# Output transposes of every second slot by DMA instead of TensorE, with the value bias taken through the output row

### What is the reference?

```python
# 16 heads of 64; Wq, Wk, Wv are 256 x 1024, Wo is 1024 x 256
def xattn(q, k, v):                      # q = layernorm(x), k = v = ctx
    qh = (q @ Wq + bq).reshape(b, n_q, H, D)
    kh = (k @ Wk + bk).reshape(b, n_k, H, D)
    vh = (v @ Wv + bv).reshape(b, n_k, H, D)
    scores = jnp.einsum('bnhd,bmhd->bhnm', qh, kh)
    scores = jnp.where(causal, -jnp.inf, scores)
    att = jax.nn.softmax(scores / np.sqrt(D), axis=-1)
    return jnp.einsum('bhnm,bmhd->bnhd', att, vh).reshape(b, n_q, H * D) @ Wo + bo
x = x + xattn(layernorm(x), ctx, ctx)
# ffn: x and h fake-quantised to 8 bits by their largest element, weights by row
x = x + down(silu(gate(xq)) * up(xq))    # 256 -> 704 -> 256
```

### Which lines change?

The outputs of the odd slots except the last (15 of 32) are no longer turned by TensorE. ScalarE copies `o` to f16, GpSimd subtracts that copy from `o` for the low part, and one DMA transpose per slot turns both parts from SBUF into `oT`. The value bias of the odd slots is left out of `oT`; five f32 matmuls in step 3 put its product with `Wo` and `bo` into one row block, which is added to x. The split of the weights is divided anew: GpSimd takes over `Wk` low of chunk 0 and all of `Wk` 1, `Wv` 1 and `Wk` 2 ahead of the first slot. The input of the next pair is normalised and split at other steps, and goes by two DMA transposes rather than one; `xT` and `cT` have room for two pairs. The steps of loads and of other preparation change as the tables show.

```diff
-        xT = sb("xT", [P, PAIRS, 2, KT, PT], f16, attn)
-        cT = sb("cT", [P, PAIRS, 2, KT, 2, P], f16, attn)
-        x16 = sb("x16", [P, 2, KT, TP, P], f16, attn)
+        xT = sb("xT", [P, 2, 2, 2, KT, 2 * P], f16, attn)
+        cT = sb("cT", [P, 2, 2, KT, 2, P], f16, attn)
+        x16 = sb("x16", [P, 2, 2, KT, 2, P], f16, attn)
...
         o = sb("o", [P, 4, 2, D], f32, attn)
-        oT = [sb(f"oT_{part}", [P, SLOTS, PT], f16, attn) for part in ("hi", "lo")]
+        o16 = sb("o16", [P, 2, 2, QT, 2, D], f16, attn)
+        oT_all = sb("oT_all", [P, SLOTS, 2, PT], f16, attn)
+        oT = [oT_all[:, :, a, :] for a in range(2)]
+        bv_wide = spare[:, 0, :, :].rearrange("p a (s c) -> p (a s) c", c=P)
...
+        o_view = o[:, :, :, :].rearrange("p (t b) h d -> p b t h d", b=2)
+
+        def by_dma(n):
+
+            return n % 2 == 1 and n < NSLOT - 1
+
+        def n_by_dma(n):
+
+            return sum(by_dma(i) for i in range(n + 1))
+
+        def n_by_pe(n):
+
+            return n + 1 - n_by_dma(n)
+
         def turned_view(n):
 
...
-        CTX_STEPS = {8 * p: p + 1 for p in range(PAIRS - 1)}
-        C_STEPS = {8 * p + 3: p + 1 for p in range(PAIRS - 1)}
-        XHI_STEPS = {8 * p + 2 + i: (p + 1, i) for p in range(PAIRS - 1) for i in range(2)}
-        XLO_STEPS = {8 * p + 3 + i: (p + 1, i) for p in range(PAIRS - 1) for i in range(2)}
-        W_STEPS = {-3: 1, -1: 2, 1: 3}
-        WQ_STEPS = {-2: 1, 0: 2, 2: 3}
+        CTX_STEPS = {0: 1, 5: 2, 12: 3}
+        C_STEPS = {2: 1, 10: 2, 17: 3}
+        XHI_STEPS = {1: (1, 0), 2: (1, 1), 8: (2, 0), 9: (2, 1), 14: (3, 0), 15: (3, 1)}
+        XLO_STEPS = {2: (1, 0), 3: (1, 1), 9: (2, 0), 10: (2, 1), 15: (3, 0), 16: (3, 1)}
+        W_STEPS = {-5: (("Wk", 0), ("Wv", 0), ("Wq", 0)), -2: (("Wq", 1),), -1: (("Wv", 2),), 0: (("Wq", 2),),
+                   1: (("Wk", 3), ("Wv", 3)), 2: (("Wq", 3),)}
+        LOW_STEPS = {-1: ("Wq", 1), 0: ("Wv", 2), 1: ("Wq", 2), 2: ("Wv", 3), 3: ("Wq", 3)}
         WO_STEPS = {3: 0, 6: 1}
-        CLIP_STEP = 8
-        STATS_STEPS = {0: 1, 5: 2, 8: 3}
-        LN1_STEPS = {8 * p + 1 + i: (p + 1, i) for p in range(PAIRS - 1) for i in range(2)}
+        WOLO_STEPS = {4: 0, 5: 1, 7: 2, 8: 3}
+        CLIP_STEP = 28
+        STATS_STEPS = {-1: 1, 5: 2, 11: 3}
+        LN1_STEPS = {0: (1, 0), 1: (1, 1), 7: (2, 0), 8: (2, 1), 13: (3, 0), 14: (3, 1)}
...
+        X_STEPS = {1: 2, 6: 3}
...
         PEAK_STEPS = {23: 0, 26: 1}
-        XB_STEPS = {5: (0, 0), 7: (0, 1), 8: (1, 0), 13: (1, 1), 18: (2, 0), 20: (2, 1), 21: (3, 0), 25: (3, 1)}
...
         WMAX_STEPS = {14: (0, 0, 3), 15: (0, 3, 6), 16: (1, 0, 3), 17: (1, 3, 6), 19: (2, 0, 2)}
...
+        LOAD_STEPS = {4: (0, 0), 7: (0, 1), 8: (1, 0), 11: (1, 1), 13: (2, 0), 14: (2, 1)}
         STEPS = range(-3, NSLOT + 1)
...
                         .then_inc(w_in[c] if c else w_first[n], 16)
-                if c == 1:
+                if c == 2:
                     sp.dma_start(x_sb[:, TP:2 * TP, :], x_v[:, TP:2 * TP, :]).then_inc(x_in[1], 16)
-                if c == 2:
-                    sp.dma_start(Wo_f[:, :, :], Wo.rearrange("(j p) n -> p j n", p=P)).then_inc(wo_in, 16)
+            sp.dma_start(Wo_f[:, :, :], Wo.rearrange("(j p) n -> p j n", p=P)).then_inc(wo_in, 16)
 
             def late_load(g):
...
                     sp.dma_start(ctx_sb[:, :, :], ctx_v[:, pair * 2:pair * 2 + 2, :]).then_inc(ctx_in_s, 16)
                 if live(g + 1):
-                    for hd in range(2):
-                        turn_probabilities(g + 1, hd)
+                    turn_probabilities(g + 1, 0)
+                if live(g - 2) and by_dma(g - 2):
+                    n = g - 2
+                    sp.wait_ge(o_lo, n_by_dma(n))
+                    if n >= SLOTS:
+                        sp.wait_ge(out_done, n // TP * TP - TP)
+                    sp.dma_start_transpose(oT_all[:, n % SLOTS].rearrange("p a (t c) -> p (a t) c", c=P),
+                                           o16[:, :, :, :, :, :].rearrange("p a b t h d -> p (a b t h d)")).then_inc(oT_in, 16)
+                if live(g + 1):
+                    turn_probabilities(g + 1, 1)
                 late_load(g)
                 if g in C_STEPS:
                     sp.wait_ge(c_lo, C_STEPS[g])
-                    sp.dma_start_transpose(cT[:, C_STEPS[g]].rearrange("p a k b c -> p (a k b) c"),
+                    if C_STEPS[g] > 1:
+                        sp.wait_ge(kv_done, SLOTS * (C_STEPS[g] - 1))
+                    sp.dma_start_transpose(cT[:, C_STEPS[g] % 2].rearrange("p a k b c -> p (a k b) c"),
                                            c16[:, :, :, :, :].rearrange("p a k b c -> p (a k b c)")).then_inc(cT_in, 16)
-                if g in XLO_STEPS and XLO_STEPS[g][1] == 1:
-                    pair = XLO_STEPS[g][0]
-                    sp.wait_ge(x_lo, 2 * pair)
-                    sp.dma_start_transpose(xT[:, pair].rearrange("p a k (t c) -> p (a k t) c", c=P),
-                                           x16[:, :, :, :, :].rearrange("p a k t c -> p (a k t c)")).then_inc(xT_in, 16)
+                if g in XLO_STEPS:
+                    pair, i = XLO_STEPS[g]
+                    sp.wait_ge(x_lo, 2 * (pair - 1) + i + 1)
+                    if pair > 1:
+                        sp.wait_ge(q_done, SLOTS * (pair - 1))
+                    sp.dma_start_transpose(xT[:, pair % 2, i].rearrange("p a k (t c) -> p (a k t) c", c=P),
+                                           x16[:, i].rearrange("p a k t c -> p (a k t c)")).then_inc(xT_in, 16)
                 for i in WT_STEPS.get(g, ()):
                     if i < 2:
...
                 if pair == 0:
-                    pool.wait_ge(bo_in, 16)
+                    pool.wait_ge(bo_done, 1)
                     pool.wait_ge(ln_done, 1)
                 else:
...
+            def weight_split(name, c, nth, done):
+
+                cols = slice(c * WC, (c + 1) * WC)
+                pool.wait_ge(w_in[c], 48)
+                nc.gpsimd.tensor_scalar(W16[name][0][:, :, cols], Wstage[name][:, :, cols], WSCALE, 0.0,
+                                        ALU.mult, ALU.add).then_inc(pool_hi, 1)
+                nc.gpsimd.tensor_scalar(Wstage[name][:, :, cols], Wstage[name][:, :, cols], WSCALE, 0.0,
+                                        ALU.mult, ALU.add).then_inc(pool_scaled, 1)
+                pool.wait_ge(pool_hi, nth)
+                pool.wait_ge(pool_scaled, nth)
+                nc.gpsimd.tensor_tensor(W16[name][1][:, :, cols], Wstage[name][:, :, cols], W16[name][0][:, :, cols],
+                                        ALU.subtract).then_inc(done, 1)
+
             first_rstd(0)
+            wk_low(0)
+            weight_split("Wk", 1, 1, wk_lo)
+            weight_split("Wv", 1, 2, wv_pool)
+            weight_split("Wk", 2, 3, wk_lo)
             pool.dma_start(clips[:, 0:1], clip_x.rearrange("(a n) -> a n", a=1)).then_inc(clip_in, 16)
             pool.dma_start(clips[:, 1:2], clip_down.rearrange("(a n) -> a n", a=1)).then_inc(clip_in, 16)
+
             def split(n, hd):
 
...
                     for hd in range(2):
                         split(g + 1, hd)
+                if live(g - 1) and by_dma(g - 1):
+                    nth = n_by_dma(g - 1)
+                    pool.wait_ge(o_hi, nth)
+                    nc.gpsimd.tensor_tensor(o16[:, 1], o_view, o16[:, 0], ALU.subtract).then_inc(o_lo, 1)
                 if (g - 1) in STATS_STEPS:
                     first_rstd(STATS_STEPS[g - 1])
-                if g in W_STEPS:
-                    wk_low(W_STEPS[g])
+                if g == 1:
+                    wk_low(3)
...
-            act.dma_start(bo_all[:, :], bo.rearrange("(a n) -> a n", a=1).broadcast_to((P, DM))).then_inc(bo_in, 16)
+            act.dma_start(bo_row[:, :], bo.rearrange("(a n) -> a n", a=1)).then_inc(bo_in, 16)
 
...
 
             def transposed_outputs(n):
-                act.wait_ge(ot_done, n + 1)
+                if by_dma(n):
+                    act.wait_ge(o_done, n + 1)
+                    if n > 1:
+                        act.wait_ge(oT_in, 16 * (n_by_dma(n) - 1))
+                    nc.scalar.activation(o16[:, 0], o_view, ACT.Copy).then_inc(o_hi, 1)
+                    return
+                act.wait_ge(ot_done, n_by_pe(n))
+                if n % 2:
+                    nc.scalar.activation(oT[0][:, n % SLOTS, :], turned_view(n)[:, :], ACT.Copy).then_inc(ot_hi, 1)
+                    return
                 nc.scalar.activation(oT[0][:, n % SLOTS, :], turned_view(n)[:, :], ACT.Identity,
                                      bias=bv_sb[:, n % SLOTS:n % SLOTS + 1]).then_inc(ot_hi, 1)
 
...
                 if g in W_STEPS:
-                    weights_hi(W_STEPS[g])
-                if g in WQ_STEPS:
-                    wq_hi(WQ_STEPS[g])
+                    weights_hi(g)
+                if g == 4:
+                    act.wait_ge(bo_psum, 1)
```

(174 more changed lines are left out.)

9 lines of the change are left out of this document (2 added, 7 removed).

### What did one profiled run look like?

How to read it: one execution, slowest core, us unless ns; L and a number is a source line. 1 busy time by engine, 2 the same in 40 slices (tenths; PEclk the granted TensorE clock), 3 DMA queues, 4 the chain that set the end, 5 groups by cost and what they waited for, 6 DMA issues and landing times.

```text
span 291.5 us, 7969 instructions
## 1 busy us (share of the span) xinstructions
PE 257.9 (88%) x3008; PEld 189.3 (65%) x3012; DVE 231.4 (79%) x469; ACT 200.5 (69%) x538; POOL 199.6 (68%) x248
## 2 busy tenths in 40 slices
PE   3788898759999999999999899999899768898882
PEld 3655666538867788877888777888697334433561
DVE  2868888927997898888798788798775854999496
ACT  1578889737667877676887677888753048995780
POOL 2349899966869887876889778987763434654083
PEclk9999999979999999999999999999999979999998
DMA  6974749895845999476568746665864000000025
GB/s 168 353 254 106 113 119 196 124 195 119 158 79 120 177 126 168 103 137 93 98 96 109 152 82 77 82 112 117 142 100 90 0 0 1 2 1 1 2 100 188
DMA packets 93426, 32.51 MB, mean 112 GB/s; under 512 B 82420, under 2 KB 93132, under 8 KB 93388
## 3 DMA queue, kind: packets, MB, share of 16 engines
q1 hardware_dynamic: 93132, 31.86, 56.6%
q10 hardware_dynamic: 192, 0.14, 0.4%
q0 software_dynamic: 64, 0.00, 0.0%
HBM read 9.58 MB, written 2.10 MB: 40 GB/s over the span
## 4 chain that ended last, share of the span: by engine, by line
PE 49%; DVE 20%; POOL 12%; ACT 6%; issue 5%; DMA 5%; SPq 1%; ACTq 1%; POOLq 0%; DVEq 0%
PE bank L1074 28%; PE pv L1074 5%; PE bank L1130 5%; POOL prob L505 5%; PE bank L1180 4%; DMA xT<-x 3%; PE bank L1302 3%; POOL prob L502 3%; DVE peaks L1029 2%; ACT prob L619 2%; PE bank L1121 2%; DVE bank L813 2%; DVE hq L1013 2%; DVE y L1052 2%; ACT hq L740 2%
## 5 line engine op out<-in xcount | busy, mean ns | idle before, releaser
L505 POOL TENSOR_TENSOR prob<-prob 128x480 f16<-128x480 f32 x64 | 70.6, 1103 | 5.3
L619 ACT ACTIVATE prob<-bank,exp_bias 128x120 f32<-128x120 f32 x256 | 71.5, 362 | 2.2 <-ACT exp_bias L613 0.2
L502 POOL TENSOR_SCALAR prob<-prob 128x480 f16<-128x480 f32 x64 | 39.7, 621 | 31.6 <-ACT prob L619 31.1
L813 DVE TENSOR_REDUCE bank<-bank 128x4 f32<-128x480 f32 x64 | 39.2, 658 | 14.5 <-PE bank L1130 14.5
L1074 PE MATMUL bank<-xT,Wq_hi 128*128 128x512 f16 x128 | 39.2, 389 | 5.3 <-DMA xT<-x 4.6
L1074 PE MATMUL bank<-Wo_hi,oT_hi 128*128 128x256 f16 x128 | 34.9, 273 | 0.3 <-DVE oT_lo L844 0.3
L1074 PE MATMUL bank<-Wo_hi,oT_lo 128*128 128x256 f16 x128 | 34.9, 272 | 0.0
L1074 PE MATMUL bank<-Wo_lo,oT_hi 128*128 128x256 f16 x128 | 34.8, 272 | 0.0
L1074 PEld LDWEIGHTS pv<-v_hi,probT 120*128 120x128 f16 x512 | 26.8, 98 | 3.7 <-issue 0.3
L634 ACT ACTIVATE k_hi<-bank,bk_sb 128x240 f16<-128x240 f32 x32 | 14.9, 465 | 20.4 <-PE bank L1074 20.4
L1074 PE MATMUL pv<-v_hi,probT 120*128 120x65 f16 x512 | 28.8, 194 | 0.0
(11 more groups left out here) (164 smaller groups left out, 706.4 us busy)
## 6 DMA issues: line engine op xcount, KB each, us to landing
x_sb<-in_x SPq DMA_DIRECT2D x4, 512.0 KB, 4.3
out<-y SPq DMA_DIRECT2D x8, 256.0 KB, 2.2
Wk_stage<-in_L_xattn_Wk SPq DMA_DIRECT2D x4, 256.0 KB, 6.8
Wv_stage<-in_L_xattn_Wv SPq DMA_DIRECT2D x4, 256.0 KB, 6.3
Wq_stage<-in_L_xattn_Wq SPq DMA_DIRECT2D x4, 256.0 KB, 7.4
Wo_f<-in_L_xattn_Wo SPq DMA_DIRECT2D x1, 1024.0 KB, 8.5
probT<-prob SPq DMA_TRANSPOSE x64, 3.1
ctx_sb<-in_ctx SPq DMA_DIRECT2D x4, 240.0 KB, 3.7
```

Source lines behind the costliest of these rows:

```text
L502: nc.gpsimd.tensor_scalar(prob16[:, ring, hd, 0, :, 0:SK], prob[:, ring, hd], 1.0, 0.0, ALU.mult, ALU.add).then_inc(split_hi[hd], 1)
L505: nc.gpsimd.tensor_tensor(prob16[:, ring, hd, 1, :, 0:SK], prob[:, ring, hd], prob16[:, ring, hd, 0, :, 0:SK], ALU.subtract).then_inc(spli ...
L619: last = nc.scalar.activation(prob[:, ring, hd, u], S_bank[hd][:, u * SK:(u + 1) * SK], ACT.Exp, bias=exp_bias[:, ring, hd, u:u + 1], scal ...
L813: nc.vector.tensor_reduce(S_bank[hd][:, 4 * SK:4 * SK + 4], S_bank[hd][:, 0:4 * SK].rearrange("p (u k) -> p u k", u=4), X, ALU.max).then_i ...
```

### How fast was the old version?

| | before |
|---|---|
| time, median of 3 runs | 292.87 us (291.69 to 295.41) |
| profiled execution's own time | 293.28 us |
| its span | 291.5 us |
| PE busy | 257.9 us (88%) |
| DVE (VectorE) busy | 231.4 us (79%) |
| ACT (ScalarE) busy | 200.5 us (69%) |
| POOL (GpSimd) busy | 199.6 us (68%) |
| DMA queue of SyncE | 56.6% of 16 engines' span |
| chain that ended last | PE 49%, DVE 20%, POOL 12%, ACT 6%, issue 5%, DMA 5% |

### What was expected?

The prediction took the matmul engine as the bound after 65 us, with GpSimd taking over in its fullest stretch. Terms of -7, +2 (bias), -4, -1 and +2 us (GpSimd) gave -8 us, so 285 us, range 277.5 to 290 us.

### Did it help?

Slower: a run takes 5.8% more time than it did.

| | before | after |
|---|---|---|
| median | 293.15 us (291.69 to 295.41) | 311.31 us (308.45 to 313.5) |
| span of the profiled execution | 291.5 us | 309.5 us |
| mean granted TensorE clock | 0.985 | 0.960 |
| PE busy | 257.9 us | 263.5 us |
| POOL busy | 199.6 us | 221.4 us |

The kernel became slower: the ratio is 1.058, with a 95% interval of 1.047 to 1.069. The range of the prediction ended at 290 us. A median and its range are over all executions of a kernel, a ratio leaves out those over 1.5% above that kernel's fastest.

A forecast was written before the change was run, and what follows sets the result against it.

The forecast's parts named there:

- such a stretch before the change: Before 65 us: PE busy 9.94 of 15 us at clock 0.89, around the late input transpose of the second pair.
- 15 x about 0.48 us, so -7 us: Output transposes leave TensorE in 15 of 32 steps, each saving about 0.48 us with the gap behind: -7 us.
- GpSimd's load is +2 us: One more subtraction per odd slot, 0.55 us per step, makes GpSimd the bound in its full stretch: +2 us.
- The way to the other side: GpSimd's subtraction delays each next split in full: 15 x 1.1 us more, about 300 us; slower overall got 0.07.
- 4 us from the stall at the turned input: Before 65 us: second pair's input prepared one step earlier and sent in halves, stall nearly whole gone, -4 us.
- 1 us from the start: At the kernel's start: a start sooner by 1 us, with weight splits moved into GpSimd's start.
- 2 us of matmuls for the bias row: Five f32 matmuls added once for the bias row, estimated at +2 us from the f32 transposes.
- ScalarE and VectorE not bounds: ScalarE swaps one copy for another and VectorE loses one; neither was taken as a bound, no size given.

### Why was the prediction wrong?

**The main cause: a DMA transpose issued too late in SyncE's queue.** The prediction had no term for the way of an odd slot's output through the queue. It priced what the change adds to GpSimd and what it takes from TensorE, and it let nothing wait for the DMA, as if it had always landed by the time the output projection asked. It had not. In each step the queue held the transpose of the output behind the transpose of the first half of the next slot's probabilities, whose wait for GpSimd's split held up all that followed. At slot 11 the data was ready at 112.14 us, the transpose left at 118.88 us, and TensorE, which wanted it at about 118.8 us, went on at 121.70 us. Seven such waits, one at the start of each of the first seven of the eight halves of the output projection, sum to 17.7 us, and each ended within 0.2 us after its transpose landed. Putting the output's transpose ahead of the probabilities' in the queue, with all the work kept, took the kernel from 311.31 us to 293.2 us. With all the work kept but no output waited for it took 289.83 us.

**The clock made four of the seven waits dearer.** After the wait of 2.9 us at 118.8 us the granted clock was 0.50 for 5.6 us, and 24 matmuls took 5.20 us. Behind three more of the waits they took 4.41 us, behind the other three 2.74 us. Over the span the mean clock fell from 0.985 to 0.960, that is from 4.4 us lost (0.015 x 291.5) to 12.4 us (0.040 x 309.5), of which 1.7 us were lost between 25 and 35 us, ahead of the first wait. The Trainium skill ("TensorE: Matmul & The Clock Gate", Part 1) says that the gate passes the clock at one of two levels, 1.2 or 2.4 GHz; this trace agrees, with matmul groups at 0.50 or 1.00 and other means only where a stretch holds both. The prediction had noted such a stretch before the change (a mean of 0.89 between 50 and 65 us), but only as something to win back.

**"15 x about 0.48 us, so -7 us": the size for one step was nearly right, the gain was not there.** The four transposes of a slot held the chain for 0.44 us, so that 15 x 0.44, 6.6 us, were due; the 0.21 us behind them are two matmuls for the mask, which stay. A step without the transposes took 5.66 us in the new kernel (103.95 to 109.61 us) and one with them 6.10 us. But with no wait for the DMA the kernel took 289.83 us, and with all slots on TensorE and the rest of the change kept 289.87 us. The gain went to GpSimd, whose busy time rose from 199.6 us to 221.4 us and which the prediction charged with +2 us only. The traces of these two runs show two places.

The larger loss is early, and the prediction had no term for it. The outputs `o` have one buffer, and VectorE may not overwrite it before GpSimd's subtraction has read it. In step 3 that subtraction stood behind the splits, so that VectorE waited for GpSimd and TensorE 2.5 us for VectorE. The chain of the run without waits for the DMA:

```profile
44.88 1.09 POOL prob L560
45.98 1.12 POOL o L571
...
47.19 0.70 DVE o L880
...
47.94 1.11 PE bank L1249 x4
49.05 2.77 PE bank L1336 x8
```

The granted clock was 0.57 from 48 to 51.5 us, and the bias matmuls took 2.77 us in place of 1.73 us. From the scores of slot 4 to those of slot 5 it was 11.7 us, 3.8 us more than the 7.9 us with all slots on TensorE; with the subtraction cut to an eighth it was 8.0 us. The second loss is later: GpSimd was the chain from 106 to 136.5 us, and behind it TensorE waited 1.4 us for turned probabilities. From the first tile of the output projection to the 24th, where 12 slots had no transposes on TensorE and 12 x 0.44 = 5.3 us were due, only 3.1 us came (137.8 us in place of 140.9 us), and with the small subtraction 4.9 us (136.1 us). With the subtraction cut to an eighth and no output waited for, the kernel took 286.84 us, 3.0 us less.

**"GpSimd's load is +2 us" failed a second time through the queue.** With the change's order kept and the subtraction cut to an eighth, the kernel took 300.26 us, 11 us less than with it. A GpSimd that runs late moves the split, the split holds the queue, and the queue holds the output: the seven transposes left 1.0 us before TensorE wanted them in the mean with the full subtraction, 1.8 us before with the small one, and took 2.7 to 5.2 us to land. The way to the other side that the prediction named, each subtraction delaying the next split, with 300 us, thus had hold of one part of the mechanism; it lacked the queue behind the split and TensorE at its end.

**The preparation: the net was right, with luck in its terms.** The prediction had 4 us from the stall at the turned input, 1 us from the start and 2 us of matmuls for the bias row against them, net 3 us. With TensorE turning all slots, the kernel with the new preparation took 289.87 us beside 293.01 us before (ratio 0.988, 0.981 to 0.995). The stall went: from the scores of slot 7 to those of slot 8 it was 6.3 us, not 11.2 us. The sooner start did not come: the scores of slot 0 began at 17.3 us before and at 17.1 to 20.6 us in the seven profiled kernels with the new preparation. In this one they began at 20.6 us, so that the scores of slot 8 began at 67.8 us in both kernels. The 2.3 us between the two spans (291.5 and 289.2 us) arose behind that, where two steps of the kernel before took 7.2 and 7.0 us in place of 6.1 us, one under VectorE's preparation and one under a later transpose of the input; the prediction had no term for them. The bias matmuls held the chain for 2.35 us in the new kernel:

```profile
48.38 1.73 PE bank L1336 x8
50.11 0.62 PE bank L1337 x2
```

**ScalarE and VectorE not bounds: right.** Neither leads the chain between 65 and 215 us in any run; VectorE's busy time fell by 7.2 us and nothing came of it. In step 3 VectorE stood between GpSimd and TensorE, but only as it waited itself.

### What carries over to other kernels?

Before work is moved to a DMA, follow one item to its landing: when the source is ready, what stands ahead of it in the issuing queue and what that waits for, and when the reader asks. An instruction whose data is ready belongs ahead of one that waits for a later step. Where the bound engine sheds little of its step (here 0.44 of 6.10 us), look at the engine that takes the work in its fullest stretch: in the kernel before, GpSimd was busy for 21.41 of 25 us from 165 to 190 us. Ask also which buffer the moved work keeps occupied and who wants to overwrite it; here one buffer for `o` handed GpSimd's delay on to VectorE and TensorE. A second queue is no free way out for transposes: the Trainium skill ("DMA: Bandwidth & Descriptors", Silent corruption: two transposing streams in flight at once) warns that such streams, issued from different queues, can corrupt each other's outputs; no run here tried it.

### What did the runs show of the hardware?

The length of a pause does not tell alone whether the clock falls. Two pauses of the kernel after, each with the dense stretch ahead of it and what came next (busy time by stretch; the granted clock is the third number from the right):

```profile
88.50:91.40 2.90, 2.90 (x55) 1.97 (x54) 1.93 (x4) 2.62 (x9) 2.82 (x4) 1.00 0.92 170
91.40:93.40 2.00, 0.00 (x0) 0.00 (x0) 1.86 (x4) 1.67 (x6) 1.92 (x4) 1.00 1.19 253
93.40:96.90 3.50, 3.44 (x17) 2.56 (x18) 1.04 (x3) 0.00 (x0) 1.56 (x2) 0.52 1.02 189
198.20:201.10 2.90, 2.90 (x56) 1.99 (x54) 2.36 (x5) 2.46 (x9) 2.82 (x5) 1.00 0.88 50
201.10:204.10 3.00, 0.15 (x6) 0.06 (x3) 2.22 (x4) 1.82 (x7) 2.84 (x5) 1.00 0.78 165
204.10:208.10 4.00, 4.00 (x52) 3.35 (x53) 2.26 (x4) 1.23 (x4) 1.10 (x1) 1.00 1.02 188
```

The pause of 2.0 us was followed by a stretch at 0.52, the one of 3.0 us by one at 1.00. So the shorter pause was followed by 24 matmuls that took 4.41 us, the longer by 24 that took 2.74 us.

The DMA transposes hardly slowed down in the median under a quarter more of them (92 in place of 74): from issue to landing the probabilities' median went from 3.1 to 3.3 us. Single ones spread: the outputs' took 2.7 to 4.9 us.
